# Another order of convolution tiles and units, and of the experts' first products, in an audio tower with attention and a mixture of experts

### What does this kernel compute?

```python
for w, g, b, s in zip(conv_ws, ln_gs, ln_bs, strides):   # 7 convolutions, 128 channels
    h = gelu(layernorm_over_channels(conv1d(h, w, s)), approximate=False)
h = layernorm(h) @ proj_w + proj_b                        # tokens of 192
h = h + attention(layernorm(h))                           # query-key for token 0, value-value for the rest
x2 = layernorm(h)
scores = sigmoid(x2 @ gate_weight.T)                      # 8 experts in 4 groups of 2
# best 2 groups, in them the best 2 experts, on scores + gate_bias; weights from scores, over their sum
h1, h3 = x2 @ w1[e].T, x2 @ w3[e].T
y = sum over e of cw[e] * ((silu(h1) * h3) @ w2[e].T)
out = h + y + shared_expert(x2)
```

### Which lines change?

In the six steps, the list of units and the calls of tiles and units on TensorE stand in another order. The two layer-0 units 6 and 7 come ahead of the G0 tiles they stood between; G0's first unit comes ahead of layer 0's unit 1; the two G1 units come together and so do the two G3 units. The rounding of unit (G3, 0) goes from VectorE to ScalarE. The filler products of the last step are eight of three tiles' width instead of six of four and six of two. In the experts' part the first two products of the shared expert's w1, which read only YH, are issued before the wait for YL; the first expert takes banks 7 and 6; ScalarE copies the residual after the first Silu instead of before the Sigmoid and rounds each hidden array after the next Silu; VectorE's ranking adds its two parts in one reduction and folds two comparisons into other instructions, and starts after the first hidden multiplication.

```diff
-UNITS = [("L0", 6), ("L0", 7), (G2, 0), (G2, 1), ("L0", 0), ("L0", 1), (G0, 0), ("L0", 2), (G0, 1), ("L0", 3),
-         (G1, 0), ("L0", 4), (G1, 1), ("L0", 5), (G3, 0), (G3, 1)]
+UNITS = [("L0", 6), ("L0", 7), (G2, 0), (G2, 1), ("L0", 0), (G0, 0), ("L0", 1), ("L0", 2),
+         (G0, 1), ("L0", 3), (G1, 0), (G1, 1), ("L0", 4), ("L0", 5), (G3, 0), (G3, 1)]
 BEHIND = [1] * 4 + [0] * 12
 UNIT = {kind: u for u, kind in enumerate(UNITS)}
 BANK = [0, 1, 2, 0, 1, 2, 0, 1, 2, 0, 1, 2, 0, 1, 2, 1]
 STAGE = [u % 4 for u in range(16)]
 
 
-VECTOR_CASTS = [[], [UNIT[G2, 1]], [], [], [UNIT[G3, 0]]]
-VECTOR_HIGH = [u for place in VECTOR_CASTS for u in place]
+VECTOR_HIGH = [UNIT[G2, 1]]
...
-STEP_FILL = {(1, "z"): 6, (STEPS, (4, 4)): 6, (STEPS, (6, 2)): 6}
+STEP_FILL = {(1, "z"): 6, (STEPS, (5, 3)): 8}
...
             def step(n):
-                if n == 1:
-                    conv(G0, n, 2, 2)
-                else:
-                    conv(G0, n, 0, 4)
-                if n == 1:
-                    layer0(6, n)
-                    conv(G0, n, 4, 2)
-                    layer0(7, n)
-                    conv(G0, n, 6, 2)
-                else:
-                    layer0(6, n)
-                    if active(G0, n):
-                        conv(G0, n, 4, 3)
-                    layer0(7, n)
-                    if active(G0, n):
-                        conv(G0, n, 7, 1)
+                layer0(6, n)
+                conv(G0, n, 0 if n > 1 else 2, 4 if n > 1 else 2)
+                layer0(7, n)
+                conv(G0, n, 4, 4)
                 turn(G2, 0, n)
                 if active(G1, n):
                     conv(G1, n, 0, 1)
@@ -686,39 +673,40 @@
                     conv(G1, n, 1, 2)
                 layer0(0, n)
                 if active(G1, n):
-                    conv(G1, n, 3, 3)
+                    conv(G1, n, 3, 2)
+                turn(G0, 0, n)
                 layer0(1, n)
-                turn(G0, 0, n)
                 if active(G1, n):
-                    conv(G1, n, 6, 2)
+                    conv(G1, n, 5, 2)
                 layer0(2, n)
+                if active(G1, n):
+                    conv(G1, n, 7, 1)
                 if active(G3, n):
-                    conv(G3, n, 0, 4)
+                    conv(G3, n, 0, 2)
                 turn(G0, 1, n)
+                layer0(3, n)
                 if active(G3, n):
-                    conv(G3, n, 4, 1)
-                layer0(3, n)
+                    conv(G3, n, 2, 2)
                 keep_busy_before("z", n)
                 if n <= GRAM_LAST:
                     gram_z(n)
                 if active(G3, n):
+                    conv(G3, n, 4, 1)
+                turn(G1, 0, n)
+                if active(G3, n):
                     conv(G3, n, 5, 2)
-                turn(G1, 0, n)
+                turn(G1, 1, n)
                 layer0(4, n)
-                turn(G1, 1, n)
                 layer0(5, n)
                 if active(G2, n):
-                    conv(G2, n, 0, 4)
+                    conv(G2, n, 0, 5)
                 turn(G3, 0, n)
-                if active(G2, n):
-                    keep_busy_before((4, 4), n)
-                    conv(G2, n, 4, 2)
+                turn(G3, 1, n)
                 if 0 < n <= GRAM_LAST:
                     gram_turn(n)
-                turn(G3, 1, n)
                 if active(G2, n):
-                    keep_busy_before((6, 2), n)
-                    conv(G2, n, 6, 2)
+                    keep_busy_before((5, 3), n)
+                    conv(G2, n, 5, 3)
...
-            def cast(place, n):
-                for u in VECTOR_CASTS[place]:
-                    if unit_active(u, n - BEHIND[u]):
-                        high_half(dve, u, n)
...
-                cast(0, n)
...
-                cast(1, n)
+                if unit_active(UNIT[(G2, 1)], n - BEHIND[UNIT[(G2, 1)]]):
+                    high_half(dve, UNIT[(G2, 1)], n)
...
+def hidden_banks(n):
+
+    return (n % 2, 2 + n % 2) if n else (7, 6)
...
+            pe.wait_ge(S["yh"], 3)
+            for part in ("ah", "al"):
+                nc.tensor.matmul(B[hidden_banks(0)[0]][:, 0:NTOK], wt["w1" + part][:, EXPERT_ORDER[0], :], YH[:], start=(part == "ah"), stop=False)
             pe.wait_ge(S["yl"], 4)
...
-                for bank, w, done, free in ((n % 2, "w1", "f1", "silu"), (2 + n % 2, "w3", "f3", "gated")):
-                    if n >= 2:
+                for bank, w, done, free in zip(hidden_banks(n), ("w1", "w3"), ("f1", "f3"), ("silu", "gated")):
+                    if n >= 3:
                         pe.wait_ge(S[free], n - 1)
                     o = B[bank][:, 0:NTOK]
-                    nc.tensor.matmul(o, wt[w + "ah"][:, e, :], YH[:], start=True, stop=False)
+                    if (n, w) == (0, "w3"):
+                        pe.wait_ge(S["sig"], 1)
+                    if (n, w) != (0, "w1"):
+                        nc.tensor.matmul(o, wt[w + "ah"][:, e, :], YH[:], start=True, stop=False)
+                        nc.tensor.matmul(o, wt[w + "al"][:, e, :], YH[:], start=False, stop=False)
                     nc.tensor.matmul(o, wt[w + "ah"][:, e, :], YL[:], start=False, stop=False)
-                    nc.tensor.matmul(o, wt[w + "al"][:, e, :], YH[:], start=False, stop=False)
                     nc.tensor.matmul(o, wt[w + "bh"][:, e, :], YS[:], start=False, stop=False)
...
-            act.wait_ge(S["xn"], GROUPS)
-            for n, some in enumerate((slice(0, 2), slice(2, 3))):
-                A(h0[:, some, :], B[KEPT[n]][:, 0:(some.stop - some.start) * D].rearrange("p (g d) -> p g d", d=D), ACT.Copy).then_inc(S["h0"], 1)
             act.wait_ge(S["gate"], 1)
-            A(sc[:], B[6][:, 0:GROUPS * EXPERTS].rearrange("p (g e) -> p g e", g=GROUPS), ACT.Sigmoid).then_inc(S["sig"], 1)
+            A(sc[:], gate_logits, ACT.Sigmoid).then_inc(S["sig"], 1)
+            def hidden_high(n):
+                act.wait_ge(S["gated"], n + 1)
+                A(UH[:, n, :], U[n % 2][:], ACT.Copy).then_inc(S["hid_high"], 1)
+
             for n in range(NFE):
                 act.wait_ge(S["f1"], n + 1)
                 if n >= 2:
                     act.wait_ge(S["gated"], n - 1)
-                A(sl[n % 2][:], B[n % 2][:, 0:NTOK], ACT.Silu).then_inc(S["silu"], 1)
-                act.wait_ge(S["gated"], n + 1)
-                A(UH[:, n, :], U[n % 2][:], ACT.Copy).then_inc(S["hid_high"], 1)
+                A(sl[n % 2][:], B[hidden_banks(n)[0]][:, 0:NTOK], ACT.Silu).then_inc(S["silu"], 1)
+                if n:
+                    hidden_high(n - 1)
+                else:
+                    act.wait_ge(S["xn"], GROUPS)
+                    for k, some in enumerate((slice(0, 2), slice(2, 3))):
+                        A(h0[:, some, :], B[KEPT[k]][:, 0:(some.stop - some.start) * D].rearrange("p (g d) -> p g d", d=D), ACT.Copy).then_inc(S["h0"], 1)
+            hidden_high(NFE - 1)
...
-                more, same = (t[:, :, 0:n, 0:n] for t in pairs)
+                more, same = (pairs[:, :, 0:n, part, 0:n] for part in range(2))
                 v.tensor_tensor(more, other, this, ALU.is_gt)
                 chained(v.tensor_tensor(same, other, this, ALU.is_equal))
                 chained(v.tensor_tensor(same, same, order[:, 0:n, 0:n].unsqueeze(1).to_broadcast(shape), ALU.mult))
-                chained(v.tensor_tensor(more, more, same, ALU.add))
-                chained(v.reduce_sum(k, more, AX.X))
+                chained(v.reduce_sum(k, pairs[:, :, 0:n, :, 0:n], AX.XY))
 
 
             order = wt["earlier"][:].rearrange("p (i j) -> p i j", i=EXPERTS)
@@ -1961,18 +1959,16 @@
             chained(v.tensor_tensor(biased[:], sc[:], wt["gate_b"][:].unsqueeze(1).to_broadcast([TOK, GROUPS, EXPERTS]), ALU.add))
             two_of = biased[:].rearrange("p t (g k) -> p t g k", k=2)
             chained(v.tensor_tensor(gs[:], two_of[:, :, :, 0], two_of[:, :, :, 1], ALU.add))
-            before(gs[:], gk[:], 4, order, (more, same))
-            chained(v.tensor_scalar(gk[:], gk[:], 1.5, None, ALU.is_lt))
             gated(0)
-            chained(v.tensor_scalar(gs[:], gk[:], -1.0, 1e30, ALU.add, ALU.mult))
+            before(gs[:], gk[:], 4, order, pairs)
+            v.tensor_scalar(gs[:], gk[:], 1.5, -1e30, ALU.is_ge, ALU.mult)
             e4 = em[:].rearrange("p t (g k) -> p t g k", k=2)
-            chained(v.tensor_tensor(e4, two_of, gk[:].unsqueeze(3).to_broadcast([TOK, GROUPS, 4, 2]), ALU.mult))
+            chained(v.scalar_tensor_tensor(e4, gk[:].unsqueeze(3).to_broadcast([TOK, GROUPS, 4, 2]), 1.5, two_of, ALU.is_lt, ALU.mult))
             chained(v.tensor_tensor(e4, e4, gs[:].unsqueeze(3).to_broadcast([TOK, GROUPS, 4, 2]), ALU.add))
             gated(1)
-            before(em[:], ek[:], EXPERTS, order, (more, same))
+            before(em[:], ek[:], EXPERTS, order, pairs)
             gated(2)
-            chained(v.tensor_scalar(ek[:], ek[:], 1.5, None, ALU.is_lt))
```

(15 more changed lines are left out.)

### Where does the old version spend its time?

The page is one execution under the profiler, slowest core; times in us unless marked ns, Lnnn a source line. Parts: engine busy times, 40 slices in busy tenths (PEclk is TensorE's granted clock), DMA queues, the critical chain, the costliest instruction groups (busy, mean ns, idle before and its releaser), DMA issues. The chain is left out here.

```text
span 253.1 us, 7020 instructions; the slowest of 8 cores (252.5 to 253.1 us)
## 1 busy us (share of the span) xinstructions
PE 227.3 (90%) x2644; PEld 179.3 (71%) x2644; DVE 202.3 (80%) x677; ACT 163.8 (65%) x309; POOL 141.4 (56%) x166
## 2 busy tenths in 40 slices
PE   4988988998999999999979989899998896979994
PEld 1738767977898899899969987555445673846763
DVE  0689899988888798889857998967568968868975
ACT  2147793899299868958995563757275697655440
POOL 3525698569578949776895844393870050003341
PEclk9999999999999999999999999999999999599999
DMA  6711510240033013002600000000000000000001
GB/s 137 208 32 63 159 33 17 55 132 23 21 101 100 0 36 104 4 14 60 185 1 3 5 3 0 3 1 0 0 3 0 0 4 1 4 0 3 0 3 47
DMA packets 8394, 9.88 MB, mean 39 GB/s; under 512 B 1981, under 2 KB 7048, under 8 KB 8360
## 3 DMA queue, kind: packets, MB, share of 16 engines
q1 hardware_dynamic: 7976, 9.03, 13.0%
q10 hardware_dynamic: 384, 0.40, 0.8%
HBM read 7.78 MB, written 0.29 MB: 32 GB/s over the span
## 5 line engine op out<-in xcount | busy, mean ns | idle before, releaser
L442 POOL TENSOR_TENSOR act<-gelu,act 128x512 f16<-128x512 f32 (+2 forms) x91 | 94.8, 1050 | 42.0 <-ACT act L406 31.2
L603 PE MATMUL Y<-conv_w_high,act 128*128 128x128 f16 x1104 | 103.9, 219 | 3.4 <-POOL act L442 2.9
L603 PE MATMUL Y<-conv_w_low,act 128*128 128x128 f16 x552 | 96.0, 219 | 0.0
L603 PEld LDWEIGHTS Y<-conv_w_high,act 128*128 128x128 f16 x1104 | 87.6, 98 | 6.7 <-POOL act L442 4.5
L1098 ACT ACTIVATE gelu<-E,ident_and_gains,gain_scaled 128x512 f32<-128x512 f32 (+2 forms) x91 | 68.2, 756 | 37.1 <-PE E L647 18.8
L603 PEld LDWEIGHTS Y<-conv_w_low,act 128*128 128x128 f16 x552 | 54.1, 98 | 3.3
L406 ACT ACTIVATE act<-gelu 128x512 f16<-128x512 f32 (+2 forms) x81 | 48.8, 610 | 0.8 <-POOL act L434 0.6
L870 DVE BATCH_NORM_STATS2 stats<-Y 128x6 f32<-128x256 f32 x96 | 36.4, 419 | 6.1 <-PE Y L603 5.7
L625 PE MATMUL E<-ident_and_gains,scaled 128*128 128x128 f32 x186 | 28.9, 277 | 4.4 <-DVE scaled L886 3.8
L886 DVE TENSOR_TENSOR scaled<-Y,rsqrt_g 128x512 f32<-128x512 f32 (+3 forms) x49 | 30.5, 659 | 0.9
L2017 POOL TENSOR_TENSOR hidden_low<-hidden,hidden_high 128x384 f16<-128x384 f32 x9 | 8.4, 932 | 34.4 <-ACT hidden_high L1736 34.4
(11 more groups left out here) (428 smaller groups left out, 428.8 us busy)
## 6 DMA issues: line engine op xcount, KB each, us to landing
windows_stacked<-windows_high_low SPq DMA_DIRECT2D x33, 40.0 KB
raw<-in_w SPq DMA_DIRECT2D x6, 192.0 KB, 2.9
raw<-in_w SPq DMA_DIRECT2D x12, 96.0 KB, 2.7
raw<-in_w SPq DMA_DIRECT2D x3, 288.0 KB, 4.1
windows<-in_windows SPq DMA_DIRECT2D x5, 160.0 KB, 2.9
windows_turned<-in_windows_turned SPq DMA_DIRECT2D x5, 160.0 KB, 2.5
conv_w<-in_wconv SPq DMA_DIRECT2D x1, 640.0 KB, 9.7
conv_w<-in_wconv SPq DMA_DIRECT2D x2, 192.0 KB, 8.7
```

The lines of the kernel that those rows point to most:

```text
L442: ins = ops.tensor_tensor(act_cols(layer, 1, col, cols, s), gelu_place(u, n)[:, c:c + cols], act_cols(layer, 0, col, cols, s), ALU.subtract)
L603: last = nc.tensor.matmul(Y[YPAIR[g]][:, n, :], src[:, part, c:c + 255:2], wt_part[:, w + tap, :], start=(k == 0), stop=(k == 3 * taps - 1))
```

### How long did it take before?

| | |
|---|---|
| time, median of 3 (lowest to highest) | 254.69 us (254.68 to 255.06) |
| the profiled execution's own time | 254.9 us |
| its span on the slowest core | 253.1 us |
| busy: TensorE, VectorE, ScalarE, GpSimd | 227.3, 202.3, 163.8, 141.4 us |

### What was expected?

TensorE was taken to set the pace in the six steps, and a chain through the last low-half subtraction, the gate and TensorE's products in the experts' part: 254.7 - 1.0 - 0.5 = 253.2 us, range 251.5 to 255.1 us.

### What happened to the run time?

Change in run time: -1.4%.

The changed kernel takes 251.8 us (251.4 to 251.97) against 254.88 us for the kernel before in the same comparison, 3.1 us less. The ratio is 0.9863, 95% interval 0.9842 to 0.9885, which of 254.88 us is 3.5 us, between 2.9 and 4.0. The profiled execution has a span of 250.0 us on its slowest core, against 253.1.

The account below looks back on a forecast made before the run.

Parts of the forecast that it names:

- 1.0 us from the six steps: Six steps on TensorE: the new order wins an eighth of the waits on other engines, about 1.0 us.
- 0.5 us from the experts' part: Experts' part: two products moved into idle time give 0.32 us, and a wait of about 0.2 us goes.
- the last step's filler: Last of the six steps: filler falls from 36 tile widths to 24, part of what the order can win.
- the listed 8.4 us of waits: TensorE, 20 to 172 us: waits of 3.4 us on scaled groups, 2.9 on low halves, 2.1 on Gelu.
- layer 0's units 6 and 7 coming ahead of G0's tiles: Six steps: this order gives ScalarE and GpSimd their work earlier; no size of its own.
- the rounding moved off VectorE: Six steps: relieves the engine behind the largest wait, 3.4 us on the scaled groups; no size of its own.
- The feared way to the other side: Six steps: new Gelu waits of about 0.4 us each cost 2.4 us, giving 255.6 us; slower had chance 0.15.
- The two products: Experts' part: two products of 0.16 us move into idle time before the last low-half subtraction ends, 0.32 us off the path.
- the additions come some tenths earlier: Experts' part: VectorE's residual additions come some tenths earlier, so TensorE's wait of about 0.2 us at 237.25 us goes.

### Why was the prediction right in direction and wrong in size?

The prediction said 253.2 us, 1.5 us faster: 1.0 us from the six steps and 0.5 us from the experts' part. The kernel got 3.1 us faster by the medians, ratio 0.9863 (0.9842 to 0.9885). The time lies in the stated range, but the gain is twice the forecast and comes from one place only: the six steps went from 135.8 to 132.2 us on TensorE, 3.5 us with rounding, and the experts' part got 0.2 us longer.

The step that failed first is the size given to the steps. That TensorE sets the pace there, and that its waits and the last step's filler are all that an order can win, was right. But the prediction put this win at an eighth of the listed 8.4 us of waits, 1.0 us, by no reading of any single wait, and gave the filler no term of its own. The filler products alone went from 1.95 to 1.30 us, and the gaps between TensorE's products in steps 3 to 6, counted from start to start, from 5.3 to 2.5 us. These vanished gaps are the main cause of the outcome. Two of these gaps recurred from step to step before. One was ahead of the turn of (G3, 0), TensorE's transposing of that group's first unit back into a bank, which waits for VectorE's scaling: 0.8 us in steps 3 and 4 and 1.1 in step 6. The other was ahead of layer 0's unit 5, which waits for Gelu to free a bank: 0.4 to 0.6 us in steps 2 to 5. A third, 1.0 us ahead of G2's last tiles in step 5, waited for a low half from GpSimd. The new order puts work between.

Parts of the new order were undone one at a time. With G3's two turns apart again, the first after four G2 tiles and not five, and the old fillers, the first wait was back and the steps took 134.0 us: about 1.1 us more for the turns and 0.65 for the filler, and step 7 took a further 0.3. With the two G3 tiles taken out from between the turns of the G1 units the second wait was back and they took 133.5 us. With layer 0's unit 4 between the G1 units again they took 132.9 us, with a gap of 0.6 us ahead of G2's last tiles in step 5. With the parts undone in the first half of each step (layer 0's units 6 and 7, layer 0's unit 1 and the G1 tiles around it) they took 132.3 us, no more than with all of the change. Together these come to 3.8 us, a little over the 3.5 won, so they are not independent; and the 0.6 us won in step 2 came back in none of them, so its cause stays open.

The prediction also misread the means. It gave a part of the win to layer 0's units 6 and 7 coming ahead of G0's tiles; undoing the first half's reorder, with them in it, cost under 0.1 us. And it had the rounding moved off VectorE relieve the largest wait: in the order of before that move alone gave 1.0017 (1.0003 to 1.003), no gain. In the new order it is needed all the same: with the rounding back on VectorE the kernel took 254.44 us, 0.9958, the steps 2.5 us longer, with new waits of 0.5 to 0.8 us at the turn of (G0, 0). In the new order TensorE reaches that turn 0.5 to 0.7 us earlier in the step, and VectorE's rounding, which stands ahead of G0's statistics, starts 0.2 to 0.7 us later; no run tells the two shares apart.

The feared way to the other side, turns and layer-0 products waiting for Gelu with units in pairs and five more roundings of 0.61 us on ScalarE, did not come: waits for Gelu fell from 2.1 to 0.5 us.

In the experts' part the sign was wrong: 26.05 us before and 26.22 after, from the gate's first product to the end. With the changed steps and the old experts' part the kernel took 251.51 us, 0.9845, at least as fast as with both. The two products did leave TensorE's path, but its wait for the residual's additions grew from 0.24 to 0.79 us, start to start, so the 0.32 us turned into waiting. The prediction had the additions come some tenths earlier. They start 9.52 us after the gate (233.24 - 223.72) instead of 9.30 us (236.31 - 227.01). One reason is the place of the ranking: VectorE stands idle for 1.47 us over Silu's table load and Silu, where it used to rank the groups. The other is GpSimd. In the kernel before, the addition of 0.96 us that the change removes took 0.96 only beside GpSimd's subtraction (232.43 to 233.50 us); the neighbouring instructions of the same size took 0.35. In the changed kernel another instruction, of 0.18 us free, met a subtraction and took 0.90. With the ranking put first again the part took 25.95 us, 0.3 us less and not the 0.6 that was expected, as two instructions then ran into GpSimd and took 1.04 and 0.97 us. In all three kernels the additions start 0.07 to 0.08 us after GpSimd's third subtraction ends, as the small multiplication ahead of them is drawn out to that end: 0.62 us before, 0.83 after.

The Trainium skill has this rule in "SBUF — State Buffer", section "SBUF: two separate sides": between GpSimd and a VectorE instruction with two SBUF inputs the shared port pair is "an exclusive lock, not a bandwidth split", and the one that starts first has it for its whole instruction. The trace agrees with it in the instructions of 0.90, 1.04 and 0.97 us: GpSimd had started 0.05 to 0.16 us earlier, and VectorE's instruction ended 0.03 to 0.2 us after GpSimd's.

### What carries over to other kernels?

In a pipelined loop that repeats, read one step's waits of the pacing engine by name and from start to start, and place a piece of ready work ahead of each. Here one more tile ahead of a turn was worth 0.2 to 0.4 us a step, and two tiles between two turns 0.5 us in each of three steps. Count filler products that go as a term of their own. When the order brings a product forward or an input later, look for the engine that has another task in program order between the two, and give that task to an engine that is idle there. An instruction's length in a profile can hold a neighbour's: before counting the removal of a long small instruction as a gain, ask what it runs beside.

### What did the runs show of the hardware?

- VectorE instructions on two SBUF tiles that started during a GpSimd subtraction lasted until it was over (0.90 for 0.18 us, 1.04 for 0.35, 0.97 for 0.36), while a reduction with one SBUF input beside one (230.48 us, 0.55 us) took what it took with none beside it (0.55 us, with the ranking put first). The multiplication of the experts' weights met the third subtraction on every core, before, after and with the ranking first.
- The profile's idle times understate TensorE's waits: a matmul of 128 columns is shown at 0.22 us though the next can start 0.056 us after it. In step 4 the turn's wait is listed at 0.63 us and costs 0.79 from start to start, and the waits listed between 64 and 156 us fell by 1.8 us (4.4 to 2.6) where steps 3 to 6 shortened by 3.2.
- The steps' times repeat to 0.1 us from core to core, but for step 1, while the start does not: the products on the expanded first weights began at 5.3 to 6.2 us on the cores of the kernel before, where the spans differ by 0.6 us.
